# One GpSimd step moved to VectorE, and three kinds of small VectorE operations written otherwise

## What was changed

1. Six operations on 128 x 1 tiles in the norms (`g_stat`, `g_var`, `g_scale`, `p_stat`, `p_var`, `p_scale`) were `tensor_scalar` with two per-partition operands; they become `scalar_tensor_tensor` with one per-partition scalar and one tensor operand, with the same arithmetic.
2. `m_both` was a `reduce_max` over the last axis of length 2 and becomes a `tensor_tensor` maximum of the two slices.
3. In `o_recip` the second reciprocal, with a rounded output, becomes a `tensor_copy` of the first one's result, and the subtraction of `o_low` follows on VectorE; GpSimd's step `o_low` is gone, from the table of times too. The wait for the DMA that read `rz2` for the previous image moves behind the first reciprocal. VectorE now waits for its own results twice in this step.

```diff
@@ -47,7 +47,7 @@
     m_both=(range(ROUNDS),), m_turn=(range(ROUNDS),), m_neg=(range(ROUNDS),), m_row=(range(ROUNDS),),
     s_scores=(range(ROUNDS), range(2 * T)), s_exp=(range(ROUNDS), range(2 * T)),
     s_pv=(range(ROUNDS), range(T)), s_out=(range(ROUNDS),),
-    o_gather=(range(2),), o_recip=(range(2),), o_low=(range(2),), o_return=(range(2),), o_move=(range(2),),
+    o_gather=(range(2),), o_recip=(range(2),), o_return=(range(2),), o_move=(range(2),),
     o_spread=(range(2),), o_divide=(range(2),), o_project=(range(2),), o_residual=(range(2),),
     i_stat=(), i_apply=(), f_out=(),
     t_project=(range(3),), t_tokens=(range(3),), t_norms=(), t_keys=(), t_matrix=(), t_keep=(),
...
@@ -1595,11 +1587,6 @@
                 pool.tensor_tensor(x3[:, :], f_num[:, :], x2[:, :], ALU.add)\
                     .then_inc(sem.f2.out, 1)
 
-            def o_low(b, g):
-                pool.wait_ge(sem.o_dve, b.at(PER.o_dve, 2 * g + 2))
-                pool.tensor_tensor(rz2[:, g, 1, :], rz[:, g, :], f32(rz2[:, g, 0, :]),
-                                   ALU.subtract).then_inc(sem.o_r, 1)
-
             def t_root(b):
                 pool.wait_ge(sem.t_ns, b.at(PER.t_ns, 1))
                 pool.tensor_tensor(t_rn[:, :], t_ns[:, :], minus_half[:, :], ALU.pow)\
@@ -1607,8 +1594,7 @@
 
             pool.wait_ge(s_folded, FOLDS)
             play(pool, dict(g_root=g_root, p_root=p_root, i_root=i_root, f_lo=f_lo, p_lo=p_lo,
-                            f_shift=f_shift, f_vlo=f_vlo, f_plo=f_plo, f_add=f_add, f_out=f_out, o_low=o_low,
-                            t_root=t_root))
+                            f_shift=f_shift, f_vlo=f_vlo, f_plo=f_plo, f_add=f_add, f_out=f_out, t_root=t_root))
 
         @block.scalar
         def _(act):
@@ -1778,8 +1764,9 @@
                 dve.bn_aggr(g_mv[:, :], g_bn[:, :, :].rearrange("p a s -> p (a s)"))\
                    .then_inc(sem.g_dve, 1)
                 dve.wait_ge(sem.g_dve, b.at(PER.g_dve, 2))
-                dve.tensor_scalar(g_mv[:, 1:2], g_mv[:, 0:1], g_mv[:, 0:1], g_mv[:, 1:2],
-                                  ALU.mult, ALU.add).then_inc(sem.g_stat, 1)
+                dve.scalar_tensor_tensor(out=g_mv[:, 1:2], in0=g_mv[:, 0:1],
+                                         scalar=g_mv[:, 0:1], in1=g_mv[:, 1:2],
+                                         op0=ALU.mult, op1=ALU.add).then_inc(sem.g_stat, 1)
 
             def g_var(b):
                 dve.wait_ge(sem.g_sum, b.at(PER.g_sum, 1))
@@ -1787,8 +1774,9 @@
                 dve.tensor_scalar(g_gs[:, :], P_CHAIN[:, 0:2], -1.0, None, ALU.mult)\
                    .then_inc(sem.chain, 1)
                 dve.wait_ge(sem.chain, chain_left("g_var", b))
-                dve.tensor_scalar(g_ve[:, 0:1], g_gs[:, 0:1], g_gs[:, 0:1], g_gs[:, 1:2],
-                                  ALU.mult, ALU.add).then_inc(sem.g_dve, 1)
+                dve.scalar_tensor_tensor(out=g_ve[:, 0:1], in0=g_gs[:, 0:1],
+                                         scalar=g_gs[:, 0:1], in1=g_gs[:, 1:2],
+                                         op0=ALU.mult, op1=ALU.add).then_inc(sem.g_dve, 1)
                 dve.wait_ge(sem.g_dve, b.at(PER.g_dve, 3))
                 dve.tensor_scalar(g_ve[:, 1:2], g_ve[:, 0:1], -1.0, EPS, ALU.mult, ALU.add)\
                    .then_inc(sem.g_veps, 1)
@@ -1798,8 +1786,9 @@
                 dve.tensor_scalar(g_ac[:, 0:1], g_rs[:, :], col("gamma0"), None, ALU.mult)\
                    .then_inc(s_scale[0], 1)
                 dve.wait_ge(s_scale[0], b.at(1, 1))
-                dve.tensor_scalar(g_ac[:, 1:2], g_gs[:, 0:1], g_ac[:, 0:1], col("beta0"),
-                                  ALU.mult, ALU.add).then_inc(sem.g_ac, 1)
+                dve.scalar_tensor_tensor(out=g_ac[:, 1:2], in0=g_gs[:, 0:1],
+                                         scalar=g_ac[:, 0:1], in1=col("beta0"),
+                                         op0=ALU.mult, op1=ALU.add).then_inc(sem.g_ac, 1)
 
             def p_stat(b):
                 x = x1[b.parity]
@@ -1810,16 +1799,18 @@
                 dve.bn_aggr(p_mv[:, :], p_bn[:, :, :].rearrange("p a s -> p (a s)"))\
                    .then_inc(sem.p_dve, 1)
                 dve.wait_ge(sem.p_dve, b.at(PER.p_dve, 2))
-                dve.tensor_scalar(p_mv[:, 1:2], p_mv[:, 0:1], p_mv[:, 0:1], p_mv[:, 1:2],
-                                  ALU.mult, ALU.add).then_inc(sem.p_stat, 1)
+                dve.scalar_tensor_tensor(out=p_mv[:, 1:2], in0=p_mv[:, 0:1],
+                                         scalar=p_mv[:, 0:1], in1=p_mv[:, 1:2],
+                                         op0=ALU.mult, op1=ALU.add).then_inc(sem.p_stat, 1)
 
             def p_var(b):
                 dve.wait_ge(sem.p_sum, b.at(PER.p_sum, 1))
                 dve.tensor_scalar(p_gs[:, :], P_CHAIN[:, 0:2], -1.0, None, ALU.mult)\
                    .then_inc(sem.chain, 1)
                 dve.wait_ge(sem.chain, chain_left("p_var", b))
-                dve.tensor_scalar(p_ve[:, 0:1], p_gs[:, 0:1], p_gs[:, 0:1], p_gs[:, 1:2],
-                                  ALU.mult, ALU.add).then_inc(sem.p_dve, 1)
+                dve.scalar_tensor_tensor(out=p_ve[:, 0:1], in0=p_gs[:, 0:1],
+                                         scalar=p_gs[:, 0:1], in1=p_gs[:, 1:2],
+                                         op0=ALU.mult, op1=ALU.add).then_inc(sem.p_dve, 1)
                 dve.wait_ge(sem.p_dve, b.at(PER.p_dve, 3))
                 dve.tensor_scalar(p_ve[:, 1:2], p_ve[:, 0:1], -1.0, EPS, ALU.mult, ALU.add)\
                    .then_inc(sem.p_veps, 1)
@@ -1829,8 +1820,9 @@
                 dve.tensor_scalar(p_ac[:, 0:1], p_rs[:, :], col("gamma1"), None, ALU.mult)\
                    .then_inc(s_scale[1], 1)
                 dve.wait_ge(s_scale[1], b.at(1, 1))
-                dve.tensor_scalar(p_ac[:, 1:2], p_gs[:, 0:1], p_ac[:, 0:1], col("beta1"),
-                                  ALU.mult, ALU.add).then_inc(sem.p_ac, 1)
+                dve.scalar_tensor_tensor(out=p_ac[:, 1:2], in0=p_gs[:, 0:1],
+                                         scalar=p_ac[:, 0:1], in1=col("beta1"),
+                                         op0=ALU.mult, op1=ALU.add).then_inc(sem.p_ac, 1)
 
             def i_stat(b):
                 dve.wait_ge(sem.chain, chain_left("o_residual", b, 1))
@@ -1872,8 +1864,9 @@
                     after(dve, (sem.m_t, b.shift(-1), PER.m_t, r + 3))
                 g, h = r // 2, r % 2
                 two = mx_half[:, 2 * g:2 * g + 2, :, T // 2 * h:T // 2 * (h + 1), :]
-                dve.reduce_max(mx1[:, h, 32 * h:32 * h + 2 * T].rearrange("p (a t) -> p a t", a=4),
-                               two.rearrange("p a e t k -> p (a e) t k"), AX.X).then_inc(sem.m_both, 1)
+                dve.tensor_tensor(mx1[:, h, 32 * h:32 * h + 2 * T].rearrange("p (a e t) -> p a e t", e=2, a=2),
+                                  two[:, :, :, :, 0], two[:, :, :, :, 1], ALU.max)\
+                   .then_inc(sem.m_both, 1)
 
             def m_neg(b, r):
                 dve.wait_ge(sem.m_t, b.at(PER.m_t, r + 1))
@@ -1943,10 +1936,13 @@
 
             def o_recip(b, g):
                 dve.wait_ge(sem.o_z, b.at(PER.o_z, (g + 1) * 16))
+                dve.reciprocal(rz[:, g, :], zt[:, g, :]).then_inc(sem.o_dve, 1)
+                dve.wait_ge(sem.o_dve, b.at(PER.o_dve, 2 * g + 1))
                 after(dve, (sem.o_row, b.shift(-1), PER.o_row, (g + 1) * 32))
-                dve.reciprocal(rz[:, g, :], zt[:, g, :]).then_inc(sem.o_dve, 1)
-                with nc.allow_low_precision(reason="rounded part of a split"):
-                    dve.reciprocal(rz2[:, g, 0, :], zt[:, g, :]).then_inc(sem.o_dve, 1)
+                dve.tensor_copy(rz2[:, g, 0, :], rz[:, g, :]).then_inc(sem.o_dve, 1)
+                dve.wait_ge(sem.o_dve, b.at(PER.o_dve, 2 * g + 2))
+                dve.tensor_tensor(rz2[:, g, 1, :], rz[:, g, :], f32(rz2[:, g, 0, :]),
+                                  ALU.subtract).then_inc(sem.o_r, 1)
 
             def o_divide(b, h):
                 dve.wait_ge(sem.o_mv[h], b.at(PER.o_mv, PER.o_mv))
```

More of the change, by code:

```diff
@@ L154 @@
     o_recip=[425.303, 505.071],
-    o_low=[426.053, 505.821],
     o_return=[426.133, 505.901],
@@ L278 @@
          o_recip=[419.7, 495.25],
-         o_low=[420.45, 496],
          o_return=[420.53, 496.35],
@@ L393 @@
          o_recip=[422.81, 504.78],
-         o_low=[423.56, 505.53],
          o_return=[423.64, 505.61],
@@ L508 @@
          o_recip=[425.24, 505.01],
-         o_low=[425.99, 505.76],
          o_return=[426.07, 505.84],
@@ L741 @@
          o_recip=[425.21, 504.98],
-         o_low=[425.96, 505.73],
          o_return=[426.04, 505.81],
@@ L856 @@
          o_recip=[418.89, 485.13],
-         o_low=[419.64, 485.88],
          o_return=[419.72, 486.06],
@@ L971 @@
          o_recip=[383.43, 443.06],
-         o_low=[384.18, 443.81],
          o_return=[384.26, 444.17],
```

## The computation

```python
# block 0: group norm (8 groups), then one head of 128 channels
h = group_norm(x) * gamma + beta
q, k, v = h @ Wq.T + bq, h @ Wk.T + bk, h @ Wv.T + bv
x = softmax(q @ k.T * 128 ** -0.5) @ v @ Wp.T + bp + h
# block 1: group norm (32 groups), 8 heads of 16 channels
q, k, v = split_heads(group_norm(x) * gn_w + gn_b)
x = softmax(q @ k.T) @ v @ wp.T + bp + x
# block 2: instance norm, then one head, as block 0, without the output projection
x = x + softmax(q @ k.T * 128 ** -0.5) @ v
# block 3: q and k of 16 channels, scaled to length 1, no softmax
x = gamma * (v.sum() + qn @ (kn.T @ v)) / (N + qn @ (kn.sum() + 1e-6))
```

## The kernel as it stood

| | before |
|---|---|
| median of 3 runs | 5967.97 us (5967.36 to 5974.95) |
| profiled execution, its time and span | 5974.95 us, 5973.0 us |
| granted TensorE clock, mean | 0.984 |
| TensorE matmuls, busy | 5625.9 us (94%) |
| VectorE, busy | 4632.9 us (78%), 5749 instructions |
| ScalarE, busy | 4113.6 us (69%) |
| GpSimd, busy | 3479.7 us (58%), 2806 instructions |

### Profiler output for the unedited kernel

The page is one execution under the profiler, slowest core; times in us unless marked ns, Lnnn a source line. Parts: engine busy times, 40 slices in busy tenths (PEclk is TensorE's granted clock), DMA queues, the critical chain, the costliest instruction groups (busy, mean ns, idle before and its releaser), DMA issues. The chain is left out here.

```text
span 5973.0 us, 83467 instructions
## 1 busy us (share of the span) xinstructions
PE 5625.9 (94%) x29330; PEld 2725.7 (46%) x29330; DVE 4632.9 (78%) x5749; ACT 4113.6 (69%) x5700; POOL 3479.7 (58%) x2806
## 2 busy tenths in 40 slices
PE   5899999999999999999999999999999999999986
PEld 3344444444444444444444444444444444444433
DVE  3777878888878888878888878888878888878762
ACT  3566777777777777677777777777777777777762
POOL 4355666655666655666655666655666555666533
PEclk7999999999999999999999999999999999999997
DMA  1011111111111111111111111111111111111100
GB/s 40 19 31 28 34 22 37 36 29 36 35 26 33 36 32 32 35 28 30 36 36 29 37 30 27 36 37 28 39 30 25 36 37 28 39 32 23 35 21 12
DMA packets 150720, 186.92 MB, mean 31 GB/s; under 512 B 45472, under 2 KB 113312, under 8 KB 150304
## 3 DMA queue, kind: packets, MB, share of 16 engines
q1 hardware_dynamic: 150304, 181.60, 13.6%
HBM read 17.93 MB, written 16.78 MB: 6 GB/s over the span
## 5 line engine op out<-in xcount | busy, mean ns | idle before, releaser
L1862 DVE TENSOR_REDUCE mx_half<-p_max 128x2 f32<-128x1024 f32 x2048 | 2500.8, 1221 | 599.8 <-PE p_max L2058 588.6
L1731 ACT ACTIVATE p<-p_head 128x1024 f32<-128x1024 f32 x2048 | 2093.1, 1022 | 996.4 <-PE p_head L2058 778.7
L1568 POOL TENSOR_TENSOR fp_lo<-fp,fp_hi 128x512 fp32r<-128x512 f32 x1024 | 1322.8, 1293 | 324.0 <-ACT fp L1708 324.0
L1589 POOL TENSOR_TENSOR fsum<-fsum,fp 128x512 f32<-128x512 f32 x768 | 1000.3, 1302 | 835.8 <-ACT fp L1708 835.5
L2058 PE MATMUL p_max<-ks,qs 63*128 63x512 f32 x4096 | 1011.9, 490 | 123.5 <-DVE mx_half L1862 66.7
L2058 PE MATMUL p_acc<-p,v 128*17 128x512 f32 x8192 | 1070.1, 599 | 0.6 <-ACT p L1731 0.5
L1706 ACT ACTIVATE fp_hi<-fp 128x512 fp32r<-128x512 f32 x1024 | 644.7, 630 | 432.4 <-DVE fp L1915 231.5
L2058 PE MATMUL p_head<-qs,ks 64*128 64x512 f32 x4096 | 912.0, 440 | 27.9 <-ACT p L1731 9.9
L2058 PEld LDWEIGHTS p_max<-ks,qs 63*128 63x128 f32 x4096 | 383.4, 183 | 1106.4 <-DVE mx_half L1862 774.1
L1708 ACT ACTIVATE fp<-fp 128x512 f32<-128x512 f32 x1024 | 632.1, 617 | 0.0
L2058 PEld LDWEIGHTS p_head<-qs,ks 64*128 64x128 f32 x4096 | 386.9, 185 | 498.3 <-ACT p L1731 355.5
(11 more groups left out here) (185 smaller groups left out, 8239.9 us busy)
## 6 DMA issues: line engine op xcount, KB each, us to landing
fsum<-f_rz SPq DMA_DIRECT2D x512, 64.0 KB, 2.2
qs<-cq_hi SPq DMA_DIRECT2D x128, 256.0 KB, 4.8
ks<-ck_hi SPq DMA_DIRECT2D x128, 256.0 KB, 5.0
x_in<-x_dram SPq DMA_DIRECT2D x32, 512.0 KB, 3.5
qs<-cq_lo SPq DMA_DIRECT2D x64, 256.0 KB, 4.5
ks<-ck_lo SPq DMA_DIRECT2D x64, 256.0 KB, 5.2
out_dram<-x SPq DMA_DIRECT2D x32, 512.0 KB, 2.7
o<-o SPq DMA_DIRECT2D x256, 32.0 KB, 2.0
```

Source lines behind the costliest of these rows:

```text
L1568: pool.tensor_tensor(fp_lo[u % 2][:, :], fp[u % 2][:, :], f32(fp_hi[u % 2][:, :]), ALU.subtract).then_inc(f.plo, 1)
L1589: pool.tensor_tensor(dst, dst, fp[u % 2][:, :], ALU.add).then_inc(f.sum, 1)
L1731: act.activation(p1[slot][:, 2 * pr:2 * pr + 2, :], P_HEAD[:, :].rearrange("p (e n) -> p e n", e=2), ACT.Exp, scale=float(DH) ** -0.5).the ...
L1862: dve.reduce_max(mx_half[:, pr, :, t, kh], P_MAX[:, :].rearrange("p (e n) -> p e n", e=2), AX.X)\
```

## Timing with the edit

Slower: a run takes 1.7% more time than it did.

The changed kernel takes 6066.44 us (median of 4 runs, 6059.42 to 6068.79) against 5968.9 us: a ratio of 1.0166 with a 95% interval of 1.0153 to 1.0179, 97.5 us slower by the medians of four. Fifteen executions of it are on record, from 6059.42 us at a mean granted TensorE clock of 0.985 to 6076.44 us at 0.981. The profiled execution has a span of 6070.5 us against 5973.0; its granted clock is 0.981 against 0.984.

A forecast was written before the change was run, and what follows sets the result against it. TensorE was taken to bound the kernel; with VectorE within 3 us of before and GpSimd's freed time slack, the sum on TensorE was 2 to 6 us less of 5968, giving 5964 us, range 5950 to 5978.

The forecast's parts named there:

- VectorE's three sums: Forecast VectorE time changes: statistics operations 10 us less, pair maxima 2.5 us less, reciprocal steps 9.7 us more.
- TensorE bounds, and meets the changed work in two places only, the running maxima and the row of reciprocals.: TensorE, busy in 94% of the span, waits for changed work only there; idle before those groups 123.5 and 4.8 us.
- Six statistics operations fall from 273 to about 204 ns, 10 us off.: VectorE's 192 norm statistics operations lose one per-partition operand, at most 69 ns each, 13 us; 10 us counted.
- The pair maximum gains 20 ns each, 2.5 us.: VectorE's 128 maxima of pairs, 185 ns each, read two strided halves instead of reducing: 20 ns less each, 2.5 us.
- The reciprocal step adds 151 ns each, 9.7 us.: VectorE's 64 reciprocal steps lose a 295 ns reciprocal, gain copy, subtraction and two waits: 151 ns more each, 9.7 us.
- GpSimd's freed queue is slack.: GpSimd loses 64 subtractions and 65.8 us of standing at them, but then mostly waits for ScalarE's exponentials: no gain.
- The way to the other side.: Longer reciprocal step delays maxima TensorE awaits, statistics in slack: some 10 us, doubled, about 5985 us; slower had chance 0.12.

## Review

### Why the prediction was wrong

**What was forecast.** No change worth the name, 5964 us, in a range of 5950 to 5978. It took 6066 us, 97.5 us more than before.

**The main cause.** The new forms of VectorE's small operations have two operands in SBUF, the memory that holds the kernel's tiles, or copy from SBUF to SBUF, and such an operation, started while a GpSimd operation is under way, ends only after that one. GpSimd is busy for 57% of the span, most of it with subtractions and additions of 1.29 us, nearly always at the same points of an image. So six small operations an image, worth 0.18 to 0.22 us each, took 0.72 to 1.29 us: two of the four pair maxima (`m_both`), the copy and the subtraction of one of the two reciprocal steps (`o_recip`), and two of the six statistics operations. VectorE was busy 143.9 us longer, where the forecast had it level. Each of the 62 pair maxima over 0.4 us ended within 0.04 us of the end of a GpSimd operation; the reduce that stood there before took 0.19 us beside the same GpSimd operation. With GpSimd's operations cut into halves of 0.74 us, the longest pair maximum went from 1.30 to 0.76 us, and an operation beside an uncut one stayed at 1.23 us. The Trainium skill, SBUF — State Buffer, section "SBUF: two separate sides", has this as a rule: VectorE and GpSimd share one pair of ports, an exclusive lock for the whole instruction, which a VectorE operation in a two-port mode needs, and one with two SBUF inputs against a GpSimd operation that reads SBUF, as those here do. The traces agree, for tiles of one element a partition too. The Trainium skill, VectorE: DVE Perf Modes, "The perf-mode tier table", gives the fp32 copy in SBUF a 2× mode; the copy of 128 x 32 took 0.84 us beside GpSimd and 0.18 us away from it, which agrees if that is the two-port mode. The same row names `tensor_scalar`; on one element a partition it took 273 ns beside GpSimd and away from it, so there it did not wait.

**The step that failed.** The forecast priced the new forms by rows of operations that never wait for GpSimd: 185 ns for copy and subtraction, from a reduce of the same size, 20 ns less than that for the pair maximum, and 204 ns for a statistics operation. It had no term for meeting a GpSimd operation. VectorE's three sums, forecast at -10, -2.5 and +9.7 us, came out at 32.8, 63.6 and 54.9 us of busy time (the last 59.3 us with its two waits).

**"TensorE bounds, and meets the changed work in two places only, the running maxima and the row of reciprocals."** The first half is right, the second is not. TensorE's idle time before `p_max`, the scores of which the maxima are taken, rose from 123.5 to 163.0 us. But the idle time before `p_sc`, the scores of block 2, rose from 3.3 to 30.4 us, and that place was in no term of the forecast; a place without a wait can get one.

**TensorE's clock, for which the forecast had no term.** In the long middle of the profiled execution TensorE's clock was granted in full before. After the change it was granted at half (1.2 GHz) in nine short stretches, each right behind two waits of TensorE, of 0.5 and 1.0 us, and an image with such a stretch took 1.8 us longer than one without (183.3 against 181.6 us). That is some 16 us, an estimate from one execution; no run sets it apart. The clean images alone went from 178.6 to 181.6 us.

**"Six statistics operations fall from 273 to about 204 ns, 10 us off."** Wrong. Four of them did fall, to 220 ns. The other two rose to 1116 and 670 ns in the mean, 32.8 us more for the six instead of 10 less. With this part alone the kernel took 37.0 us more. Behind the operation in `p_stat`, one microsecond longer, TensorE waits 1.0 us in 29 of the 32 images, where it waited up to 0.13 us before, and stretches at half clock in six images add to it.

**"The pair maximum gains 20 ns each, 2.5 us."** Wrong in its size on VectorE, where it cost 63.6 us (682 against 185 ns, 128 times), and close in the total by luck: with this part alone the kernel took 5.9 us more. Behind the pair maximum VectorE waited for TensorE's next scores anyway, and its waits there fell from 588.6 to 538.6 us. A similar time (73.0 us) spent there by an added maximum with one operand also cost 5.9 us.

**"The reciprocal step adds 151 ns each, 9.7 us."** The shape was right, and the terms for copy and subtraction were mis-sized: 185 ns each was assumed, 476 and 675 ns were measured. This part alone cost 52.4 us, close to one for one. Right behind the stretched subtraction, with no idle time between in the trace, VectorE subtracts the shifts from the scores `p_sc`, and the new idle time before `p_sc` (27.0 us) is all in this part.

**"GpSimd's freed queue is slack."** Right as far as the runs can tell: the 65.8 us for which it stood before the subtraction are gone, and its longest waits, for ScalarE, grew (835.5 to 922.6 us before `fsum`). No run shows a gain from it.

**The way to the other side.** The forecast named 5985 us, for a longer reciprocal step that lands between two maxima for which TensorE already waits, while the statistics lie in slack. A slower kernel by way of the reciprocal step was right. The place was mostly another: with that step alone changed, TensorE's idle time rose by 12.9 us before `p_max` and by 27.0 us before `p_sc`. The statistics were not in slack. The rise of 17 us was a sixth of the measured one, as it went by the same 185 ns.

**Is it VectorE's time, and not the new order?** The statistics change nothing in the order and cost 37.0 us. In the old kernel, with nothing moved, one-operand maxima put into the reciprocal step, `p_stat` and `g_var` (108.8 us busy in all) made it 79.7 us slower, where the real parts at these places cost 89.4 us. The parts sum to 95.3 of 97.5 us. But the parts at these places made VectorE busy only 87.7 us longer; at the rate of the added maxima that is 64 us, an estimate, so some 25 us stay open. The clock is a little of it; the two waits of VectorE for its own results in the reciprocal step were not tried alone.

**What the trace before showed of it.** A row that was not used: before the change, VectorE's product of `f_num` and `fsum`, 128 x 512 with both inputs in SBUF, took 900 ns in the mean, while the difference of `p_sc` and the shifts, of the same size with one input in PSUM, where TensorE's results land, took 680 ns:

```profile
L1933 DVE TENSOR_TENSOR f_num<-f_num,fsum 128x512 f32<-128x512 f32 x128 | 115.1, 900 | 35.3 <-DMA fsum<-f_rz 26.7 <-ACT f_num L1721 7.4
```

The view of the single lines shows it, for a second product too (minimum, median, maximum in ns):

```profile
L1933 DVE TENSOR_TENSOR f_num<-f_num,fsum x128: 680/693/1645, 78.8 to 5937.3; 128x512 f32<-128x512 f32 x128
L1993 DVE TENSOR_TENSOR qa<-tm,t_rn x32: 283/1374/1377, 514.0 to 5952.0; 128x128 f32<-128x128 f32 x32
```

The 62 products that started inside a GpSimd operation took 1.13 us in the mean, the other 66 took 0.69 us and none over 0.70. A mean far above the minimum, for an operation of fixed size, is here the mark of a wait that the profile counts as busy time.

### What to carry to other kernels

Before a small VectorE operation gets a second SBUF input, or becomes a copy from SBUF, look at what GpSimd runs at that moment: it costs up to the rest of that GpSimd operation, here 1.1 us against 0.01 saved where the pair maximum met none (0.174 against 0.185 us). Read minimum, median and maximum of an operation's line rather than its mean, and compare with the timeline of GpSimd. What the lost time is worth depends on what stands behind the operation: where VectorE soon waits for TensorE anyway, 63.6 us of it cost 5.9 us; where the next operation on TensorE's path follows back to back, 54.9 us cost 52.4 us. And read the granted clock image by image: here nine stretches at half clock stood right behind a new wait of TensorE.

### What was not expected of the hardware

- A VectorE operation on one element a partition took 1.23 us when it started just behind the start of a GpSimd operation of 1.28 us, and 0.22 us otherwise; its size does not protect it.
- `tensor_scalar` with two per-partition operands took 273 ns on the same tiles and never waited, in 29 of 32 cases inside a GpSimd operation; neither did the reduce (185 ns) nor the reciprocal (295 ns).
- GpSimd's operations that were already under way paid nothing for it: the subtractions for `fp_lo` took 1290 ns after and 1293 ns before. But 58 GpSimd operations of the kernel before started during the product of `f_num` and `fsum`, and took longer than others of their kind: 29 additions to `fsum` took 1.72 us in the median instead of 1.28.
- Two cases do not fit one wait for one operation: the copy of 3.57 us in the run with cut operations, and one statistics operation (`p_scale`, 225.08 us into the changed kernel) that took 0.22 us inside a GpSimd operation of 0.54 us on one element a partition.
